# Graph attention on one core: edge attributes loaded as long overlapping pieces and turned at strides, query rows loaded from ScalarE's queue

### What is the reference?

```python
Q_h = (x @ Wq + bq).reshape(N, H, D)
K_h = (x @ Wk + bk).reshape(N, H, D)
V_h = (x @ Wv + bv).reshape(N, H, D)
E = (edge_attr @ We + be).reshape(-1, H, D)
score = K_h[src_idx] * Q_h[dst_idx] / jnp.sqrt(D) * E
score = jnp.exp(jnp.clip(score.sum(-1, keepdims=True), -5.0, 5.0))
wV = jax.ops.segment_sum(V_h[src_idx] * score, dst_idx, num_segments=N)
Z = jax.ops.segment_sum(score, dst_idx, num_segments=N)
out = _layernorm(x + (wV / (Z + 1e-06)).reshape(N, H * D))
```

### Which lines change?

A block of the turn used to be 32 neighbouring edges by 32 features, loaded as runs of 32 floats. Now partition i of 32 takes 16 whole neighbouring edge rows of a chunk in one run, less a few features at its ends: 15 * 96 + 32 floats, 5888 bytes, once for each third of the features with another start. A row of 96 floats thus lands three times, and the turn reads 32 of every 96 floats and writes its columns at a stride of 16. The ring holds 8 chunks loaded by fours in place of 16 loaded by eights. Query rows are issued by ScalarE in the step, seven chunks ahead, in place of SyncE's loop of half rounds. Some scratch tiles move into other tiles' memory to make room.

```diff
+RUN = CHUNK // SQ
-EA_RING = 16
-EA_GROUP = 8
-EA_AHEAD = 12
+EA_RING = 8
+EA_GROUP = 4
+EA_AHEAD = 8
...
-        ea_mem = sb("ea_mem", [P, EA_RING * CHUNK])
-        ea = ea_mem[0:D, :].rearrange("p (c e) -> p c e", e=CHUNK)
+        ea_mem = sb("ea_mem", [P, EA_RING * RUN * D])
+        ea = ea_mem[0:D, :].rearrange("p (c b f) -> p c b f", b=RUN, f=D)
+        ea_runs = ea_mem[0:D, :].rearrange("p (c e) -> p c e", e=RUN * D)
...
+        def edge_runs(edge, chunks, k):
+
+            return edge_attr[bass.ds(edge, chunks * CHUNK), :].rearrange("(c i b) f -> i c (b f)", i=SQ, b=RUN)[
+                :, :, k:k + (RUN - 1) * D + SQ]
...
                 for k in range(0, D, SQ):
-                    engine.dma_start(ea[k:k + SQ, slot:slot + chunks, :].rearrange("i c (b f) -> i (c b) f", f=SQ),
-                                     edge_attr[bass.ds(edge, chunks * CHUNK), k:k + SQ].rearrange(
-                                         "(b i) f -> i b f", i=SQ)).then_inc(ea_in[g], 16)
+                    engine.dma_start(ea_runs[k:k + SQ, slot:slot + chunks, 0:(RUN - 1) * D + SQ],
+                                     edge_runs(edge, chunks, k)).then_inc(ea_in[g], 16)
+
+        def squares(slot):
+
+            return ea[:, slot, :, 0:SQ]
...
+        def load_queries(engine, u, base):
+
+            engine.dma_start(q_win[:, u, :], q_dram[bass.ds(base * PARTS, SEL_READ), :]).then_inc(q_win_in[u], 16)
...
@@ SyncE
-            def half_round(s, h, bases):
-
-                sp.wait_ge(pe_step, s - HALF)
-                sp.sem_inc(loads_allowed, 1)
-                for k in range(min(HALF, C - s) if isinstance(s, int) else HALF):
-                    base = sp.value_load(base_tab[0:1, bass.ds(s + k, 1)], min_val=0, max_val=N - 1) if bases is None else bases[k]
-                    load_queries(h * HALF + k, base)
...
@@ ScalarE, step of the edge stage
                     nc.scalar.activation(away[:, u % 2, :], dst_b[0:SEL, w, :], ACT.Abs,
                                          bias=minus_id[:, bass.ds(t, 1)]).then_inc(away_done, 1)
+                    if not isinstance(s, int) or m >= 0 and r < C:
+                        if base is None:
+                            base = act.value_load(base_tab[0:1, bass.ds(r, 1)], min_val=0, max_val=N - 1)
+                        load_queries(act, (u - 1) % RING, base)
                     act.wait_ge(away_done, t + 1)
...
@@ VectorE, step of the edge stage
-                    nc.vector.transpose(eaT[0:D, v, :], ea[:, w, :]).then_inc(ea_turned, 1)
+                    nc.vector.transpose(eaT[0:D, v, :].rearrange("d (i b) -> d b i", b=RUN), squares(w)).then_inc(ea_turned, 1)
```

More of the change, by code:

```diff
@@ L110, in sem @@
             return ctx.enter_context(nc.semaphore(name))
-        iota_i = sb("iota_i", [P, P], I32)
         part_i = sb("part_i", [P, 1], I32)
@@ L127, in gnn_kernel @@
         kv_out = kv_mem[:, 4 * BATCH * D:12 * BATCH * D].rearrange("p (u j d) -> p u j d", j=BATCH, d=2 * D)
-        ea_mem = sb("ea_mem", [P, EA_RING * CHUNK])
-        ea = ea_mem[0:D, :].rearrange("p (c e) -> p c e", e=CHUNK)
+        iota_i = kv_mem[:, 12 * BATCH * D + CHUNK * 3 // 2:12 * BATCH * D + CHUNK * 3 // 2 + P].bitcast(I32)
+        ea_mem = sb("ea_mem", [P, EA_RING * RUN * D])
+        ea = ea_mem[0:D, :].rearrange("p (c b f) -> p c b f", b=RUN, f=D)
+        ea_runs = ea_mem[0:D, :].rearrange("p (c e) -> p c e", e=RUN * D)
         src_nat = ea_mem[0:NQ, 0:NJ * CHUNK]
         dst16 = ea_mem[0:NQ, NJ * CHUNK:NJ * CHUNK * 3 // 2].bitcast(I16)
-        q_out = ea_mem[:, NJ * CHUNK * 3 // 2:NJ * CHUNK * 3 // 2 + 2 * BATCH * PARTS * D].bitcast(BF16).rearrange(
+        dst_nat = ea_mem[0:NQ, EA_RING * RUN * D - NJ * CHUNK:EA_RING * RUN * D]
+        q_out = ea_mem[:, EA_GROUP * RUN * D:EA_GROUP * RUN * D + 2 * BATCH * PARTS * D].bitcast(BF16).rearrange(
             "p (u j k d) -> p u j k d", j=BATCH, k=PARTS, d=D)
@@ L141, in gnn_kernel @@
         xT = accT[0:DA, 0:N]
-        spare = sb("spare", [P, NJ * CHUNK])
-        dst_nat = spare[0:NQ, 0:NJ * CHUNK]
         dst_end_row = kv_mem[0:1, 12 * BATCH * D:12 * BATCH * D + CHUNK].bitcast(I32)
@@ L152, in gnn_kernel @@
         base_tab = sb("base_tab", [1, C], I32)
[L153 to L156, removed]
+        base_all = msg_mem[:, 2 * BATCH * D:2 * BATCH * D + C].bitcast(I32)
+        id_mem = sb("id_mem", [P, C])
+        minus_id = id_mem[0:SEL, :]
+        extra_tab = id_mem[SEL:SEL + 1, :].bitcast(I32)
+        most_mem = sb("most", [P, 1], I32)
+        most = most_mem[SEL:SEL + 1, :]
         rel = sb("rel", [P, C * G])
@@ L173, in gnn_kernel @@
         f_oh = oh[:, 0, :, :]
-        x_res = spare[:, 0:4 * BATCH * D].rearrange("p (u j d) -> p u j d", j=BATCH, d=D)
+        x_res = sb("x_res", [P, 4 * BATCH * D])[:, :].rearrange("p (u j d) -> p u j d", j=BATCH, d=D)
         y = kv_mem[:, 0:OUT_RING * BATCH * D].rearrange("p (u j d) -> p u j d", j=BATCH, d=D)
@@ L239, in gnn_kernel @@
         src_copied = sem("src_copied")
-        loads_allowed = sem("loads_allowed")
         slots_taken = sem("slots_taken")
@@ L406, in _ @@
             run_batches(sp, node_batch, BATCHES, 3)
-            def load_queries(u, base):
-                sp.dma_start(q_win[:, u, :], q_dram[bass.ds(base * PARTS, SEL_READ), :]).then_inc(q_win_in[u], 16)
-            def half_round(s, h, bases):
-                sp.wait_ge(pe_step, s - HALF)
-                sp.sem_inc(loads_allowed, 1)
-                for k in range(min(HALF, C - s) if isinstance(s, int) else HALF):
-                    base = sp.value_load(base_tab[0:1, bass.ds(s + k, 1)], min_val=0, max_val=N - 1) if bases is None else bases[k]
-                    load_queries(h * HALF + k, base)
             sp.wait_ge(src_turned, NJ)
@@ L437, in _ @@
             for u in range(RING):
[L438 to L447, removed]
+                load_queries(sp, u, first_bases[u])
+            load_edges(sp, EA_GROUP, 1)
             sp.wait_ge(most_ready, 1)
@@ L457, in further @@
                 for k in range(0, D, SQ):
-                    sp.dma_start(ea[k:k + SQ, 0, :].rearrange("i (b f) -> i b f", f=SQ),
-                                 edge_attr[bass.ds(first_edge, CHUNK), k:k + SQ].rearrange("(b i) f -> i b f", i=SQ)).then_inc(f_ea_in, 16)
+                    sp.dma_start(ea_runs[k:k + SQ, 0:1, 0:(RUN - 1) * D + SQ], edge_runs(first_edge, 1, k)).then_inc(f_ea_in, 16)
                 sp.dma_start(dst_b[0:SEL, 0, :], dst16_dram[bass.ds(c * CHUNK, CHUNK)].rearrange(
@@ L783, in _, with step @@
             act.wait_ge(node_id_ready, 1)
-            def step(s, u, _):
-                m, t, w = s - 1, s + DEPTH, (u + DEPTH) % RING
+            def step(s, u, base):
+                m, t, w, r = s - 1, s + DEPTH, (u + DEPTH) % RING, s + RING - 1
                 if not isinstance(s, int) or 0 <= m < C:
@@ L805, in step @@
                 if u % EA_GROUP == EA_AHEAD % EA_GROUP and (not isinstance(s, int) or 0 <= s and s + EA_AHEAD < C):
+                    if isinstance(s, int) and s == 0:
+                        act.wait_ge(ea_turned, EA_GROUP)
                     load_edges(act, s + EA_AHEAD, (u + EA_AHEAD) % EA_RING // EA_GROUP)
-            run_steps(act, step, C, 1, lead=DEPTH, unroll=IDX_RING, ahead=EA_AHEAD + EA_GROUP)
+            run_steps(act, step, C, 1, lambda i: [base for k in range(2) for base in load_bases(act, i * IDX_RING + (k + 1) * RING - 1)],
+                      lead=DEPTH, unroll=IDX_RING, ahead=EA_AHEAD + EA_GROUP)
             def further(c, extra):
@@ L975, in step @@
                     nc.vector.tensor_scalar(score[:, ua % 2, :], raw_score[:, :], -5.0, 5.0, ALU.max, ALU.min).then_inc(score_ready, 1)
-            run_steps(dve, step, C, SUM_LAG, lambda i: [base for k in range(2) for base in load_bases(dve, i * EA_RING + k * RING - SUM_LAG)],
-                      lead=DEPTH, unroll=EA_RING, ahead=DEPTH + EA_GROUP)
+            run_steps(dve, step, C, SUM_LAG, lambda i: [base for k in range(2) for base in load_bases(dve, i * IDX_RING + k * RING - SUM_LAG)],
+                      lead=DEPTH, unroll=IDX_RING, ahead=DEPTH + EA_GROUP)
             def further(c, extra):
@@ L990, in further @@
                 taken(dve, f_ea_in, 16 * (D // SQ))
-                nc.vector.transpose(eaT[0:D, 0, :], ea[:, 0, :]).then_inc(f_turned, 1)
+                nc.vector.transpose(eaT[0:D, 0, :].rearrange("d (i b) -> d b i", b=RUN), squares(0)).then_inc(f_turned, 1)
                 taken(dve, f_dst_in, 16)
```

### What does the profiler show before the change?

How to read it: one execution, slowest core, us unless ns; L and a number is a source line. 1 busy time by engine, 2 the same in 40 slices (tenths; PEclk the granted TensorE clock), 3 DMA queues, 4 the chain that set the end, 5 groups by cost and what they waited for, 6 DMA issues and landing times.

```text
span 4382.8 us, 59928 instructions
## 1 busy us (share of the span) xinstructions
PE 3065.8 (70%) x16776; PEld 2968.9 (68%) x16777; DVE 2558.1 (58%) x6851; ACT 1327.3 (30%) x2885; POOL 3271.1 (75%) x3332
## 2 busy tenths in 40 slices
PE   6777677676676677776766767766766667667674
PEld 6777666666666676666666766666766666667664
DVE  3665556555555555555565555555555655556556
ACT  4432222223232232232232222222322222223224
POOL 4577777777777777777777777777777777777775
PEclk8555555555555555555555555555555555555555
DMA  8775665666656656656666666566566666665653
GB/s 221 167 150 129 145 138 131 144 137 135 142 130 142 141 130 145 138 132 143 139 134 141 136 138 142 130 143 141 131 143 137 132 143 134 138 141 132 142 128 106
DMA packets 1527181, 612.47 MB, mean 140 GB/s; under 512 B 1387303, under 2 KB 1448306, under 8 KB 1526923
## 3 DMA queue, kind: packets, MB, share of 16 engines
q0 software_dynamic: 155616, 321.69, 29.6%
q10 hardware_dynamic: 1240182, 238.81, 29.2%
q1 hardware_dynamic: 131355, 51.67, 4.9%
HBM read 589.46 MB, written 22.46 MB: 140 GB/s over the span
## 4 chain that ended last, share of the span: by engine, by line
POOL 67%; issue 22%; DMA 4%; DVE 3%; POOLq 1%; ACTq 1%; SPq 1%; PE 1%; ACT 1%; DVEq 0%
POOL kv_mem L555 67%; DMA kv_mem<-kv_table,src_idx 2%; ACTq L363 1%; DMA kv_mem<-in_x_dram 1%; DMA q_table<-ea_mem 1%; DVE kqe L956 1%; DVE kqe L953 0%; DVE msg_mem L960 0%; DVE y_stats L1055 0%; POOLq L47 0%; PE bank L615 0%; DVE raw_score L966 0%; POOLq L553 0%; SPq L398 0%; ACT away L795 0%
## 5 line engine op out<-in xcount | busy, mean ns | idle before, releaser
L555 POOL DMA_INDIRECT kv_mem<-kv_table,src_idx x3224 | 3204.4, 994 | 1063.3 <-issue 970.5
L669 PE MATMUL bank<-w_e,eaT 97*128 97x96 f32 x6448 | 1625.5, 434 | 1220.4 <-DVE eaT L972 1219.2
L669 PEld LDWEIGHTS bank<-w_e,eaT 97*128 97x128 f32 x6448 | 1445.4, 329 | 1296.4 <-DVE eaT L972 1287.5
L953 DVE TENSOR_TENSOR kqe<-kv_mem,bank 128x384 f32<-128x384 f32 x806 | 444.1, 551 | 1442.8 <-DMA kv_mem<-kv_table,src_idx 1434.7
L679 PE MATMUL bank<-oh,msg_mem 128*104 128x32 f32 x6448 | 1258.3, 359 | 11.9 <-DVE msg_mem L960 11.9
L679 PEld LDWEIGHTS bank<-oh,msg_mem 128*104 128x104 f32 x6448 | 1211.2, 293 | 12.6 <-DVE msg_mem L960 12.6
L790 ACT ACTIVATE msg_mem<-score 128x32 f32<-128x32 f32 x806 | 184.7, 229 | 2929.5 <-DVE score L975 2192.0
L795 ACT ACTIVATE away<-dst_b,minus_id 96x512 bf16<-96x512 int16 x806 | 570.9, 708 | 0.0
L972 DVE STREAM_TRANSPOSE eaT<-ea_mem 96x512 f32<-96x512 f32 x806 | 561.7, 697 | 0.0
L798 ACT ACTIVATE ohT<-away 96x512 bf16<-96x512 bf16 x806 | 507.3, 629 | 25.5
L960 DVE TENSOR_TENSOR msg_mem<-kv_mem,msg_mem 128x384 f32<-128x384 f32 x806 | 447.7, 556 | 34.5 <-ACT msg_mem L790 34.5
(11 more groups left out here) (90 smaller groups left out, 471.4 us busy)
## 6 DMA issues: line engine op xcount, KB each, us to landing
ea_mem<-in_edge_attr_dram ACTq DMA_DIRECT2D x294, 512.0 KB
dst_b<-dst_by_chunk ACTq DMA_DIRECT2D x199, 408.0 KB
kv_mem<-kv_table,src_idx POOLq DMA_INDIRECT x3224
q_win<-q_table SPq DMA_DIRECT2D x806, 19.9 KB
kv_table<-kv_mem SPq DMA_DIRECT2D x25, 336.0 KB
q_table<-ea_mem SPq DMA_DIRECT2D x25, 252.0 KB
kv_mem<-in_x_dram SPq DMA_DIRECT2D x25, 168.0 KB
spare<-in_x_dram SPq DMA_DIRECT2D x25, 168.0 KB
```

The costliest lines, as they stand in the source:

```text
L555: pool.indirect_dma_start(kv[:, slot, g, :], None, kv_dram[:, :], bass.IndirectOffsetOnAxis(ap=src_idx[:, u, g:g + 1], axis=0)).then_inc(k ...
L669: nc.tensor.matmul(e_ps[v][:, g * D:(g + 1) * D], eaT[:, v, g * P:(g + 1) * P], w_e[:, :], start=True, stop=True)
L953: nc.vector.tensor_tensor(kqe[:, :, :], kv[:, ua, :, 0:D], q_ps[v][:, 0:G * D].rearrange("p (g d) -> p g d", g=G), ALU.mult).then_inc(kq_d ...
```

### What were the times without the change?

| | |
|---|---|
| time, median of 3 runs | 4400.23 us (4397.59 to 4402.16) |
| the profiled execution: time, span | 4384.56 us, 4382.8 us |
| busy: GpSimd, TensorE, VectorE, ScalarE | 75%, 70%, 58%, 30% of the span |
| chain that ended last | GpSimd 67%, issue 22%, DMA 4%, VectorE 3% |
| granted TensorE clock | 0.508 of full speed |
| moved by DMA | 612.47 MB in 1527181 packets, 140 GB/s |

### What did the forecast say?

GpSimd's indirect gathers and their issue were taken to bound the edge stage. From 4400 us, 25 for gathers and 8 for the start were subtracted, giving about 4367 us, range 4260 to 4490.

### What happened to the run time?

Slower: a run takes 9.1% more time than it did.

The changed kernel took 4798.63 us (4790.51 to 4800.74), the kernel before beside it 4397.45 us: a ratio of 1.091, 95% interval 1.0898 to 1.0922. It is 401 us slower, outside the forecast range and on the other side.

The account below looks back on a forecast made before the run.

Parts of the forecast that it names:

- the transfer time is off the path: Edge stage: GpSimd's gathers and their issue make about 4175 of 4383 us; eight gathered chunks in the ring cover attribute transfers.
- the engines still have room: DMA engines in the edge stage: 455 MB of attributes would cost at most about 42%, priced by the gather queue.
- ScalarE gets 806 more issues; both have slack: Edge stage: ScalarE's 806 added issues and VectorE's possibly longer 0.70 us transpose were both taken to fit in slack.
- The expected 25 us from shorter gathers: GpSimd's gathers: shorter, steadier DMA bursts return some 25 of the 142 us above the undisturbed 0.95 us each.
- The named way to the other side: Gathers meet VectorE's message product in nearly every chunk, adding about 155 us, giving 4555 us; slower had chance 0.40.
- The start was to return 8 us: Before the first chunk: fewer chunks and descriptors shorten SyncE's attribute load and query store, returning 5 to 10 us.
- The longer turn: VectorE's 0.70 us transpose in the edge stage may lengthen with strides, but has slack.

### Why was the prediction wrong?

The main cause: loading every attribute row three times raised the bytes moved from 612.47 to 909.62 MB, and the DMA engines were full for much longer (from 2000 to 2900 us a share of 0.95 or more in 83 of 150 windows of 6 us, and in 30 before; a mean share of 0.86 in the edge stage against 0.64). The small loads that the next chunks need then take long to issue. ScalarE, which now issues the query rows between its instructions, was held up to 11.65 us by one issue; VectorE waited 1644 us for its exponential, and GpSimd, whose gathers may run only eight chunks ahead of the messages, waited 574 us in place of 41. With under a third of the bytes in each piece, which leaves out the attributes of 11 of every 16 edges, and the number of packets, the issues and their engines unchanged, the kernel took 4362 us (one run) instead of 4799.

Full engines are not the whole of it. The kernel before had stretches at a share of 1.32 and 215 GB/s, with pieces of 128 bytes, and its query issues took 2.14 us at most from 200 us on. Long pieces alone do no harm either: in the run with under a third of the bytes, pieces of 1664 bytes held no query issue over 0.51 us. With the tripled bytes on SyncE's queue, ScalarE's longest query issue took 10.14 us beside pieces of 1280 to 1532 bytes (96% of the bytes) and 15.72 us beside pieces of 5888. So the bytes have to be there, and with them longer pieces hold longer; how much of the 401 us is due to the length was not parted.

- The prediction said that the change touches no gather and that the transfer time is off the path as long as the ring of eight chunks covers it. The condition was the right one, but it didn't hold: GpSimd's wait for messages grew by 533 us, because query and destination issues beside the attribute loads held ScalarE. The prediction did not name this wait.
- The step that failed is "the engines still have room". It priced the attribute bytes by the gathers' rate at 42% of the engines at most. The average was nearly that: the queue with them took 51.6% of a longer run, some 9 points of it for destinations and query rows (9.2% where these had a queue to themselves), and all queues together had a share of 0.86 in the edge stage. But a mean share is no room. In each group of four chunks the engines are full first and slack after (shares of 1.03, 1.03, 0.73 and 0.91 in four windows of 6 us in a row), and what counts is how long a query issue or a gather takes in the full part. The Trainium skill, SBUF — State Buffer, section "Door 1: The DMA port swizzle", states that a transfer into partitions 0 to 31 reaches 8 of the 16 DMA ports, with 189 GB/s measured and an asymptote near 218. The full windows here moved 220 GB/s on average, with loads into 32 partitions and gathers side by side, which lies near it. No run here changed the number of partitions, so it is not shown that this is the limit.
- "ScalarE gets 806 more issues; both have slack" failed with it. The prediction put their cost at nothing, without a duration for them; ScalarE was busy for only 30% of the span. With the old attribute loads the 798 issues that came to ScalarE, and its table loads with them, did cost nothing that shows (4392 us beside 4382, one run), so as such they are cheap; beside the tripled attribute bytes they hold the engine that makes them. That holds whichever queue the long load is on: with the attributes on SyncE's queue, ScalarE's query issues had a median of 2.74 us and the kernel took 4945 us. With the query loads left out, the destination issues took 0.29 us in the same queue as the long load, where they had a median of 4.68 us. The Trainium skill, DMA: Bandwidth & Descriptors, section "SWDGE vs HWDGE vs iDMA", states that each DMA engine serves its queues in turn. No trace here shows the turns, but a queue of one's own gave no way past the long load: both kernels with the query rows and the long load on different queues were slower, 4945 and 5442 us, than the one with both on ScalarE's.
- The expected 25 us from shorter gathers came, and more: their mean fell from 994 to 975 ns, 62 us over 3224 gathers. It gave no time back, since GpSimd no longer set the end. The named way to the other side, a gather slowed by VectorE's message product in every chunk (4555 us), didn't happen; that a slower kernel was given a chance of 0.40 doesn't make its cause foreseen.
- The start was to return 8 us and lost instead. SyncE's attribute issues before the first chunk did get shorter, 1.60 us at most in place of 3.79, but the query store on the chain took 21.25 us, not 9.99, a first query issue of SyncE took 9.24 us behind it, and the first product with query rows came 12.8 us later (166.2 against 153.4). Half as many chunks are more bytes, 2.26 MB in place of 1.57; that this delayed the store was not tested.
- The longer turn (697 to 1026 ns) was rightly put off the path: in the run with under a third of the attribute bytes it took 1023 ns, and the kernel took 4362 us, beside 4382 before.

How the 401 us divide: leaving out the query loads gave 4574 us (one run), so about 225 us came with them. That is the held ScalarE, with its 96 table loads of 1.85 us, and 16 MB of transfers; it is hardly query rows that came late, for which TensorE waited 16 us in all. In the other 177 us the chain ran through gathers under way (56% of it, 2% in the kernel before), so these come late behind the bytes. Shorter pieces help in part: with the attributes on SyncE's queue 4744 in place of 4945 us, and 4436 us without query loads (one run). Given the long pieces, moving the query rows to ScalarE limited the loss: with them on SyncE the kernel took 5442 us. What stays open is how much is due to the length of the pieces, how long an engine's turn with one packet lasts, and why an issue holds its engine so long; the traces show the hold, not its inside.

### What carries over to other kernels?

Price more bytes by the full stretches and not by the mean share: look at windows as short as one load, and ask which small loads fall due while the engines are full. Fewer packets are no gain when the attribute bytes triple: 1527181 packets and 612 MB ran at 4397 us, 371391 packets and 910 MB at 4799 us. An engine that computes on the chain and issues DMA is held with its issues; look at their longest duration and not at the shortest. Handing them to an idle engine is no cure by itself: with the query rows issued by SyncE the kernel took 5442 us.

### What was not expected of the hardware?

- One DMA issue of 20 KB held its engine up to 11.65 us (ScalarE), 15.72 us with the long load on another queue, and 46.12 us on SyncE's own queue; the shortest of these issues took 0.24 us, and with under a third of the attribute bytes none took more than 0.51 us on ScalarE.
- The 16 engines, at a share of 0.95 or more, moved 178 to 260 GB/s in windows of 6 us (220 on average, 13.8 GB/s for each engine). By the page of the profile, the attribute queue's 550.82 MB took 51.6% of 16 engines over 4791.7 us, 13.9 GB/s for each engine's packet time, although the pieces are 5888 bytes; the queue with pieces of 1280 to 1532 bytes came to 13.4 GB/s (467.80 MB in 46.1% of 4729.3 us). The Trainium skill, DMA: Bandwidth & Descriptors, section "Specifications", gives about 27 GiB/s for an engine. For this mix of loads the measurement, about half of that, decides; no run shows what sets it.
- A 32x32 block turn that reads 32 of every 96 floats and writes at a stride of 16 took 1026 ns where the contiguous one took 697 ns.
